# Expert biases as one fp32r pass over stacked high and low parts, and new orders of the work beside the loop

## The chip, the cores and the metric

The kernel runs on 8 cores of one Trainium2 chip; each core takes 8 of the 64 batch entries, and the cores exchange nothing. The metric is device time in microseconds of the slowest core, as a median of runs. Engines are named as in the profile: PE is TensorE, PEld its weight load, DVE is VectorE, ACT is ScalarE, POOL is GpSimd, SP is SyncE.

## The reference, cut to what matters

Input x is (64, 128, 128) and adj (64, 128, 128), all float32. Four residual blocks follow each other:

```python
x = x + _L0_gnn_ref(_layernorm(x), adj, eps, W1, b1, W2, b2)          # h = relu(((1+eps) x + adj x) W1 + b1) W2 + b2
x = x + _L0_ffn_ref(_layernorm(x), Wg, bg, W1, b1, W2, b2)            # 8 experts, hidden 256, top 2, weights 0 or 1
x = x + _L1_gnn_ref(_layernorm(x), adj, W1, b1, W2, b2, fusion_w)     # 5 node groups among the first 25 tokens
x = x + _L1_ffn_ref(_layernorm(x), router_w, w1, b1, w2, b2)          # 8 experts, hidden 128, top 2, softmax weights
# in both ffn blocks:
y = gelu(x @ W1[e] + b1[e]) @ W2[e] + b2[e]
out = sum over e of weight[token, e] * y[token, e]
```

What the change touches is the last term: the sum over e of weight[token, e] * b2[e], a product of a (tokens x 8) matrix with an (8 x 128) one, in both ffn blocks. In layer 0 the weights are 0 or 1; in layer 1 they are two softmax shares of a token.

## The kernel before, in words

Per core the 8 entries of 128 tokens are 8 blocks of 128 x 128. Layer 0 takes them in groups of 2, 4 and 2 blocks (SIZES). Its graph part is agg0 (L810), hid0 in two halves (L820) and x1 (L827). For the ffn a block is layer-normed, transposed (xt, L840) into a high part in fp32r (ScalarE, L409) and the rest (VectorE, L615), scored (L852, L853), and two of eight experts are chosen on VectorE (pick, L618). In layer 1 the first 25 tokens of each block go through the graph part and the 103 others do not, so the tokens are packed anew: two packs of 3 blocks, then one of 2 that holds the 25-token pieces.

The loop runs over STEPS: 48 steps of one group and one expert, steps 0 to 7 for group 0, 8 to 15 for group 1, 16 to 23 for group 2, 24 to 31 and 32 to 39 for the two packs, 40 to 47 for the last. In a step TensorE makes z (W1 times x by three fp32r passes over high and low parts, L775 to L777; two chunks in layer 0, one in layer 1), ScalarE applies gelu (L389), TensorE makes y two steps later (LAG, fp32, L797: two passes for each 128 x 128, so a record is one pass), and VectorE adds weight * y to the sums one step after that (acc, L534). Three z buffers, eight of gelu's output and two of y tie the engines: z of chunk q waits for gelu q - 3, y of step i for acc of step i - 2.

All else is "beside the loop": PE_PLACES, ACT_PLACES and DVE_PLACES name for each engine, in order, which other piece of work stands where, as (name, number, step, part); step -1 is before the loop. An engine carries out its list strictly in order, and POOL_PLACES is GpSimd's list with no loop. These orders are written out by hand. Semaphores see to the data. "stats", "norm" with 0 to 4 are the layer norms: VectorE makes the variance, GpSimd raises it to -0.5 (rstd, L470), VectorE applies it (normed, L587). "norm0" in GpSimd's list adds a bias to x (x_b2_add, L477). "eye" (L597) adds to adj, "split" i makes the high (ScalarE, L442) and low part (VectorE, L713) of piece i of the experts' first weights; z of steps 0, 1 wants piece 0, of steps 2, 3 piece 1, and so on. "warm" k issues WARM[k] bf16 matmuls of 256 columns on zeros (L943) that nothing uses; warm 1 waits for x of group 0 and warm 2 for its rstd.

The bias term, before: the chosen weights of a group (128 tokens x blocks * 8) are transposed on TensorE (rows, L859), copied to SBUF by ScalarE (L419, rows_t, fp32), multiplied on TensorE in fp32 with b2_diag (L868), which holds the (8 x 128) bias once for each block on a diagonal, so that one matmul serves 2, 3 or 4 blocks (256, 384 or 512 columns), and added by VectorE to the sums (b2add, L558). That is done six times: "rows0", "b2mix0", "b2add0" for the three groups, "1" for the two packs, "2" for the last.

SyncE loads, in this order: x and adj of group 0, gnn0, x and adj of group 1, weight pieces 0, 6, 1, x and adj of group 2, pieces 7, 2, 8, 3, 9, then b2_diag, block, middle, pieces 4, 5, late, pieces 10 and 11.

## Time and profile before

| | us |
|---|---|
| median of 3 runs | 132.5 |
| lowest, highest | 131.78, 132.7 |
| the profiled execution, its own time | 132.35 |
| its span (slowest core, core 7) | 130.0 |
| spans of the other cores | 128.2 to 129.4 |

The span runs from the first to the last instruction of a core; what lies around it is in the time too. Starts and lengths in the rows further down are in us from the span's start. An engine's busy time counts its instructions from start to end as the profiler models them; matmuls are pipelined, so a matmul's own length is longer than the distance to the next one, and the chain of waits, which cuts each piece where the next begins, shows the distances.

### The profile page before, as it was taken

Reading aid. Unit: us, or ns where it says so; the run is one execution under the profiler, and the core shown is the slowest. Engines: PE = TensorE matmul, PEld = TensorE weight load, DVE = VectorE, ACT = ScalarE, POOL = GpSimd, SP = SyncE. Lnnn points to the kernel's source line nnn. Section 1 sums busy time; section 2 is a strip of 40 time slices with the busy share of each in tenths; the row PEclk is TensorE's granted clock in tenths of the full one; section 3 lists DMA queues with packets and bytes.
Section 4 is the critical chain, followed back from the end, with each engine's and each line's share of the span. In section 5 each row is a group of like instructions: output and inputs, shape, how many; then the busy total and the mean of one; then the engine's idle time right before and its main releaser. Section 6 shows DMA issues by size and latency. Waiting matters only on the chain.

```text
span 130.0 us, 2492 instructions; the slowest of 8 cores (128.2 to 130.0 us)
## 1 busy us (share of the span) xinstructions
PE 119.5 (92%) x853; PEld 105.5 (81%) x853; DVE 89.4 (69%) x364; ACT 53.2 (41%) x106; POOL 19.8 (15%) x29
## 2 busy tenths in 40 slices
PE   6493899999999999999999999999999999997991
PEld 4282549997996899999999799977899799886880
DVE  0627766999656553835366999879998448899772
...
DMA packets 4563, 7.47 MB, mean 57 GB/s; under 512 B 530, under 2 KB 2600, under 8 KB 4424
## 3 DMA queue, kind: packets, MB, share of 16 engines
...
q8 instruction: 7, 0.11, 0.4%
q10 hardware_dynamic: 144, 0.10, 0.3%
q14 instruction: 4, 0.03, 0.1%
HBM read 6.59 MB, written 0.52 MB: 55 GB/s over the span
## 4 chain that ended last, share of the span: by engine, by line
PE 77%; DVE 10%; issue 6%; DMA 2%; POOL 2%; ACT 1%; DVEq 0%; POOLq 0%
PE y L797 31%; PE z L775 8%; PE z L777 8%; PE z L776 8%; DVE out_r L534 3%; PE pc L909 2%; DMA x_in<-in_x 2%; POOL rstd L470 2%; PE pb L820 2%; PE pc L820 2%; PE pc L827 2%; PE y L943 2%; DVE stats L576 1%; PE pa L868 1%; DVE normed L587 1%
## 5 line engine op out<-in xcount | busy, mean ns | idle before, releaser
L797 PE MATMUL y<-stage,hid 128*128 128x128 f32 x384 | 56.0, 277 | 1.4 <-DVE out_r L534 1.2
L389 ACT ACTIVATE hid<-z,tiny 128x256 f32<-128x256 f32 (+2 forms) x72 | 38.6, 544 | 40.3 <-PE z L777 40.3
L797 PEld LDWEIGHTS y<-stage,hid 128*128 128x128 f32 x384 | 50.6, 191 | 5.2 <-issue 3.6
L775 PE MATMUL z<-xt_hi,w_hi 128*128 128x256 f32 (+2 forms) x72 | 28.9, 402 | 0.0
L534 DVE SCALAR_TENSOR_TENSOR x<-y,chosen,x 128x128 f32<-128x128 f32 x58 | 17.7, 345 | 14.6 <-PE y L797 14.4
L777 PE MATMUL z<-xt_hi,w_lo 128*128 128x256 f32 (+2 forms) x72 | 23.0, 320 | 0.0
L776 PE MATMUL z<-xt_lo,w_hi 128*128 128x256 f32 (+2 forms) x72 | 22.9, 318 | 0.0
L470 POOL TENSOR_TENSOR rstd<-var_eps,pow_half 128x2 f32<-128x2 f32 (+3 forms) x11 | 9.1, 824 | 57.1 <-DVE var_eps L581 57.0
L534 DVE SCALAR_TENSOR_TENSOR out_r<-y,share,out_r 128x128 f32<-128x128 f32 x48 | 13.6, 343 | 3.8 <-PE y L797 3.3
L775 PEld LDWEIGHTS z<-xt_hi,w_hi 128*128 128x128 f32 x72 | 13.8, 191 | 1.7 <-issue 0.9
L777 PEld LDWEIGHTS z<-xt_hi,w_lo 128*128 128x128 f32 x72 | 13.6, 188 | 0.7
L776 PEld LDWEIGHTS z<-xt_lo,w_hi 128*128 128x128 f32 x72 | 13.8, 192 | 0.0
L943 PE MATMUL y<-warm 128*128 128x256 bf16 x55 | 8.8, 315 | 1.1 <-DVE warm L745 1.1
L943 PEld LDWEIGHTS y<-warm 128*128 128x128 bf16 x55 | 5.8, 111 | 3.2 <-DVE warm L745 1.1
L534 DVE SCALAR_TENSOR_TENSOR out_c<-y,share,out_c 128x128 f32<-128x128 f32 x16 | 4.9, 346 | 1.3 <-PE y L797 1.0
L576 DVE BATCH_NORM_STATS2 stats<-x_in 128x6 f32<-128x128 f32 x8 | 1.8, 282 | 5.0 <-DMA x_in<-in_x 5.0
L503 POOL TENSOR_TENSOR fw<-pow_base,fw 128x5 f32<-128x5 f32 x1 | 1.2, 1166 | 25.7 <-DVE fw L720 25.7
L380 ACT ACTIVATE w_hi<-stage 128x512 fp32r<-128x512 f32 x6 | 3.8, 626 | 2.5 <-DMA stage<-in_e_w 2.5
L713 DVE TENSOR_TENSOR w_lo<-stage,w_hi 128x512 fp32r<-128x512 f32 x6 | 4.0, 685 | 0.0
L489 POOL TENSOR_TENSOR power<-pow_base,exponent 128x3 f32<-128x3 f32 (+1 forms) x3 | 2.4, 805 | 8.7 <-DVE exponent L637 8.7
L587 DVE TENSOR_SCALAR normed<-x_in,mean_var,rstd 128x128 f32<-128x128 f32 x8 | 2.7, 390 | 1.4 <-POOL rstd L470 1.4
L810 PE MATMUL pc<-adj,normed 128*128 128x128 f32 x8 | 1.2, 288 | 2.6 <-DVE normed L587 2.6
...
## 6 DMA issues: line engine op xcount, KB each, us to landing
...
```

What stands on the lines that cost most here:

```text
L380: return nc.scalar.activation(dst, src, ACT.Copy)
L389: nc.scalar.activation(hid[:, q % HID_RING, 0:w], z[q % Z_RING][:, 0:w], ACT.Gelu, bias=bias)\
L470: nc.gpsimd.tensor_tensor(rstd[k][:, at], var_eps[k][:, at], pow_half[:, 0:at.stop - at.start], ALU.pow)\
L534: return V.scalar_tensor_tensor(out=to, in0=y[i % Y_RING][rows, j * P:(j + 1) * P], scalar=weights_of[kind][rows, b, e:e + 1], in1=src[row ...
L587: last = V.tensor_scalar(normed[k][:, b, :], src[:, b, :], mean_var[k][:, b, 0:1], rstd[k][:, b:b + 1], ALU.subtract, ALU.mult)
L713: V.tensor_tensor(w_lo[:, at], stage[:, i, :], w_hi[:, at].bitcast(F32), ALU.subtract)\
L775: mm(dst, w_hi[:, cols], xt_hi[kind][:, span], start=True, stop=False)
L776: mm(dst, w_hi[:, cols], xt_lo[kind][:, span], start=False, stop=False)
L777: mm(dst, w_lo[:, cols], xt_hi[kind][:, span], start=False, stop=True).then_inc(s["z_ready"], 1)
L797: last = mm(y[i % Y_RING][:, j * P:(j + 1) * P], hid[:, q % HID_RING, j * P:(j + 1) * P], stage[:, piece, at:at + P], start=(c == 0), stop ...
L820: mm(hid0_bank(n, c)[:, 0:g], g0_w1[:, c * P:(c + 1) * P], agg0_t[:, 0:g], start=True, stop=True)\
L943: mm(y[1][:, 0:2 * P], warm[:, 0:P], warm[:, :], start=True, stop=True)
```

## The change

The bias term is done in fp32r. TERMS = (2, 3) says how many copies of the weights are stacked: in layer 0, where weights are 0 or 1, two copies against the high and low parts of the bias; in layer 1 three copies (high against high, high against low, low against high). The chosen weights are written by VectorE in two or three copies into a tensor padded to 4 blocks of 8, set to zero by GpSimd at the start; the transpose has 64 or 96 columns on its loaded side. ScalarE copies the result, rounded to fp32r; in layer 1 VectorE overwrites the last 32 rows with the remainder. The bias arrives in three copies (96 x 1024 in place of 32 x 1024); ScalarE rounds all of it, VectorE overwrites the middle third with the remainder. The four lists of places are new throughout. The numbers of warm matmuls (WARM) stay.

```diff
+TERMS = (2, 3)
+STACK = PACK * E
...
 PE_PLACES = [
-    ("warm", 0, -1, 0), ("agg0", 0, -1, 0), ("warm", 1, -1, 0), ("hid0", 0, -1, 0), ("hid0_end", 0, -1, 0),
-    ("warm", 2, -1, 0), ("warm", 3, -1, 0), ("x1", 0, -1, 0), ("agg0", 1, -1, 0), ("warm", 4, -1, 0),
-    ("hid0", 1, -1, 0), ("hid0_end", 1, -1, 0), ("warm", 5, -1, 0), ("xt0", 0, -1, 0), ("x1", 1, -1, 0),
-    ("score0", 0, 0, 2), ("warm", 6, 0, 3), ("warm", 7, 1, 3), ("agg0", 2, 2, 1), ("rows0", 0, 2, 2),
-    ("xt0", 1, 3, 0), ("hid0", 2, 4, 0), ("score0", 1, 4, 0), ("hid0_end", 2, 4, 1), ("b2mix0", 0, 4, 1),
-    ("x1", 2, 6, 1), ("rows0", 1, 6, 2), ("b2mix0", 1, 8, 1), ("xt0", 2, 10, 1), ("score0", 2, 11, 2),
...
+    ("warm", 0, -1, 0), ("warm", 1, -1, 0), ("agg0", 0, -1, 0), ("warm", 2, -1, 0), ("hid0", 0, -1, 0),
+    ("warm", 3, -1, 0), ("hid0_end", 0, -1, 0), ("x1", 0, -1, 0), ("warm", 4, -1, 0), ("warm", 5, -1, 0),
+    ("agg0", 1, -1, 0), ("warm", 6, -1, 0), ("hid0", 1, -1, 0), ("hid0_end", 1, -1, 0), ("warm", 7, -1, 0),
+    ("xt0", 0, -1, 0), ("x1", 1, -1, 0), ("score0", 0, 0, 0), ("agg0", 2, 1, 0), ("xt0", 1, 5, 0), ("rows0", 0, 5, 0),
+    ("hid0", 2, 5, 0), ("hid0_end", 2, 6, 2), ("score0", 1, 7, 1), ("x1", 2, 7, 2), ("b2mix0", 0, 8, 1),
...
+    ("rows1", 0, 25, 3), ("b2mix1", 0, 27, 0), ("xt1", 1, 30, 0), ("score1", 1, 31, 3), ("agg1", 0, 32, 2),
+    ("hid1", 0, 33, 0), ("hid1", 1, 33, 0), ("rows1", 1, 33, 0), ("supp_t", 0, 34, 0), ("supp", 0, 34, 3),
+    ("b2mix1", 1, 34, 3), ("conv", 0, 35, 2), ("fuse", 0, 36, 3), ("xt2", 0, 39, 0), ("score2", 0, 39, 3),
+    ("rows2", 0, 42, 0), ("b2mix2", 0, 43, 1),
 ]
 ACT_PLACES = [
...
+    ("agg0", 2, 2, 0), ("split", 3, 3, 2), ("xt0", 1, 4, 0), ("rows0", 0, 5, 2), ("hid0", 2, 5, 2),
+    ("hid0_end", 2, 6, 2), ("b2", 0, 6, 3), ("split", 4, 7, 0), ("rows0", 1, 11, 1), ("split", 5, 11, 3),
...
 DVE_PLACES = [
     ("stats0", 0, -1, 0), ("eye", 0, -1, 0), ("norm0", 0, -1, 0), ("stats0", 1, -1, 0), ("eye", 1, -1, 0),
-    ("gate", 0, -1, 0), ("norm0", 1, -1, 0), ("x1", 0, -1, 0), ("stats0", 2, -1, 0), ("stats1", 0, -1, 0),
-    ("norm1", 0, -1, 0), ("split", 0, -1, 0), ("norm0", 2, -1, 0), ("eye", 2, -1, 0), ("xt0", 0, -1, 0),
-    ("split", 1, -1, 0), ("x1", 1, -1, 0), ("stats1", 1, -1, 0), ("score0", 0, -1, 0), ("norm1", 1, -1, 0),
-    ("split", 2, -1, 0), ("split", 3, 1, 3), ("xt0", 1, 3, 0), ("block", 0, 4, 1), ("score0", 1, 4, 2),
...
-    ("stats3", 1, 26, 2), ("b2add1", 0, 26, 3), ("norm3", 1, 28, 3), ("stats2", 1, 29, 2), ("xt1", 1, 29, 3),
...
+    ("norm0", 1, -1, 0), ("x1", 0, 0, 0), ("split", 0, 0, 0), ("gate", 0, 0, 1), ("stats1", 0, 0, 1),
+    ("norm1", 0, 0, 3), ("stats0", 2, 0, 3), ("xt0", 0, 1, 0), ("eye", 2, 1, 0), ("split", 1, 1, 1),
+    ("norm0", 2, 1, 2), ("x1", 1, 1, 2), ("stats1", 1, 2, 0), ("score0", 0, 2, 3), ("split", 2, 2, 3),
+    ("norm1", 1, 3, 3), ("split", 3, 5, 0), ("xt0", 1, 5, 0), ("block", 0, 6, 2), ("b2", 0, 7, 0), ("x1", 2, 7, 1),
+    ("b2add0", 0, 7, 2), ("stats1", 2, 9, 1), ("norm1", 2, 10, 0), ("score0", 1, 10, 2), ("block_scale", 0, 13, 1),
...
+    ("xt1", 0, 22, 2), ("b2add0", 2, 22, 3), ("split", 5, 22, 3), ("score1", 0, 24, 3), ("rows1", 0, 26, 2),
+    ("stats3", 1, 27, 2), ("b2add1", 0, 27, 3), ("norm3", 1, 29, 1), ("xt1", 1, 30, 3), ("stats2", 1, 31, 1),
+    ("norm2", 0, 31, 2), ("norm2", 1, 31, 3), ("score1", 1, 32, 0), ("hid1", 0, 32, 2), ("hid1", 1, 32, 2),
+    ("rows1", 1, 33, 1), ("b2add1", 1, 34, 2), ("conv", 0, 35, 3), ("x3c", 0, 36, 2), ("stats4", 0, 37, 0),
+    ("norm4", 0, 38, 0), ("xt2", 0, 39, 2), ("score2", 0, 40, 2), ("rows2", 0, 42, 3), ("b2add2", 0, 43, 3),
 ]
...
 POOL_PLACES = [
-    ("stats0", 0, -1, 0), ("stats0", 1, -1, 0), ("norm0", 0, -1, 0), ("norm0", 1, -1, 0), ("stats0", 2, -1, 0),
-    ("stats1", 0, -1, 0), ("stats1", 1, -1, 0), ("norm0", 2, -1, 0), ("stats1", 2, -1, 0), ("degree", 0, -1, 0),
...
+    ("stats0", 0, -1, 0), ("norm0", 0, -1, 0), ("stats0", 1, -1, 0), ("stats1", 0, -1, 0), ("norm0", 1, -1, 0),
+    ("stats0", 2, -1, 0), ("norm0", 2, -1, 0), ("stats1", 1, -1, 0), ("degree", 0, -1, 0), ("stats1", 2, -1, 0),
...
-        b2_diag = sb("b2_diag", [PACK * E, 2, PACK * P])
+        b2_diag = sb("b2_diag", [TERMS[1] * STACK, 2, PACK * P])
+        b2_part = sb("b2_part", [TERMS[1] * STACK, 2, PACK * P], F32R)
...
+        weights = [sb(f"weights{k}", [P, len(BLOCKS[k]), TERMS[min(k, 1)], PACK, E]) for k in range(3)]
+        rows_t = [sb(f"rows_t{k}", [TERMS[min(k, 1)] * STACK, len(BLOCKS[k]), P], F32R) for k in range(3)]
...
             def rows_copy(k, n):
                 act.wait_ge(ex[k]["rows_ps"], n + 1)
-                count = BLOCKS[k][n] * E
-                at = n + (0, GROUPS, GROUPS + PACKS)[k]
-                copy(rows_t[0:count, at, :], bank[k][n][0:count, 0:P]).then_inc(ex[k]["rows_t"], 1)
+                copy(rows_t[k][:, n, :], bank[k][n][0:TERMS[min(k, 1)] * STACK, 0:P]).then_inc(ex[k]["rows_t"], 1)
+
+            def b2_high(_):
+                act.wait_ge(s["b2_loaded"], 16)
+                copy(b2_part[:, :, :], b2_diag[:, :, :]).then_inc(s["b2_hi"], 1)
...
+            for k in range(3):
+                nc.gpsimd.memset(weights[k][:, :, :, :, :], 0.0).then_inc(s["weights_zero"], 1)
             nc.gpsimd.memset(supp_t[:, :, :], 0.0).then_inc(s["supp_t_zero"], 1)
...
-                                    ALU.is_ge).then_inc(ex[0]["rows"], 1)
+                    dve.wait_ge(s["weights_zero"], 1)
+                    V.tensor_tensor(weights[0][:, n, :, 0:g, :], wide(order[0][:, at, :], 1, TERMS[0]),
+                                    wide(sorted_order[0][:, at, 1:2].to_broadcast([P, g, E]), 1, TERMS[0]), ALU.is_ge)\
+                        .then_inc(ex[0]["rows"], 1)
...
+            def rows_rest(k, n):
+                low = slice((TERMS[1] - 1) * STACK, TERMS[1] * STACK)
+                dve.wait_ge(ex[k]["rows_t"], n + 1)
+                V.tensor_tensor(rows_t[k][low, n, :], bank[k][n][low, 0:P], rows_t[k][low, n, :].bitcast(F32), ALU.subtract)\
+                    .then_inc(ex[k]["rows_lo"], 1)
+
+            def b2_rest(_):
+                dve.wait_ge(s["b2_hi"], 1)
+                low = slice(STACK, 2 * STACK)
+                V.tensor_tensor(b2_part[low, :, :], b2_diag[low, :, :], b2_part[low, :, :].bitcast(F32), ALU.subtract)\
+                    .then_inc(s["b2_split"], 1)
...
             def rows_mm(k, n):
-                count = BLOCKS[k][n] * E
                 pe.wait_ge(ex[k]["rows"], n + 1)
-                nc.tensor.transpose(bank[k][n][0:count, 0:P], flat(weights_of[k][:, groups[k][n], :]), ident[:, :])\
+                nc.tensor.transpose(bank[k][n][0:TERMS[min(k, 1)] * STACK, 0:P],
+                                    weights[k][:, n, :, :, :].rearrange("p t b e -> p (t b e)"), ident[:, :])\
                     .then_inc(ex[k]["rows_ps"], 1)
 
             def b2mix(k, n):
-                pe.wait_ge(ex[k]["rows_t"], n + 1)
+                pe.wait_ge(ex[k]["rows_lo" if k else "rows_t"], n + 1)
                 if k == 0 and n == 0:
-                    pe.wait_ge(s["b2_loaded"], 16)
-                mm(bank[k][n][:, 0:width(k, n)], rows_t[0:count, at, :],
-                   b2_diag[0:count, 1 if k else 0, 0:width(k, n)], start=True, stop=True).then_inc(ex[k]["b2_ps"], 1)
+                    pe.wait_ge(s["b2_split"], 1)
+                layer = 1 if k else 0
+                mm(bank[k][n][:, 0:width(k, n)], rows_t[k][:, n, :], b2_part[0:TERMS[layer] * STACK, layer, 0:width(k, n)], start=True, stop=True).then_inc(ex[k]["b2_ps"], 1)
```

## Rows read from the trace of the kernel before

**Rows 1.** The page's head and busy shares, core 7.

```profile
span 130.0 us, 2492 instructions; the slowest of 8 cores (128.2 to 130.0 us)
PE 119.5 (92%) x853; PEld 105.5 (81%) x853; DVE 89.4 (69%) x364; ACT 53.2 (41%) x106; POOL 19.8 (15%) x29
```

**Rows 2.** Busy time by stretch, core 7: PE, PEld, DVE, ACT, POOL, granted clock, DMA.

```profile
22.00:34.00 12.00, 12.00 (x98) 10.91 (x98) 11.31 (x53) 7.73 (x19) 1.70 (x2) 1.00 0.26 84
34.00:46.00 12.00, 12.00 (x84) 10.47 (x83) 6.51 (x24) 6.18 (x13) 1.69 (x2) 1.00 0.01 2
...
90.00:100.00 10.00, 9.87 (x73) 9.28 (x74) 9.52 (x46) 3.71 (x8) 2.41 (x3) 1.00 0.01 2
```

**Rows 3.** Line 775, first and last start: core 5, then core 7.

```profile
L775 PE MATMUL z<-xt_hi,w_hi x72: 280/366/525, 20.7 to 123.9; 128*128 128x256 f32 x40, 128*128 128x512 f32 x16, 128*128 128x384 f32 x16
...
L775 PE MATMUL z<-xt_hi,w_hi x72: 279/366/527, 21.2 to 124.5; 128*128 128x256 f32 x40, 128*128 128x512 f32 x16, 128*128 128x384 f32 x16
```

**Rows 4.** The chain that ended last: start, us on the chain, what.

```profile
15.23 2.08 PE pc L820 x2
17.30 1.30 PE pb L820 x2
...
29.38 0.43 PE pb L820 x2
...
31.58 0.62 PE pa L868 x2
...
40.16 1.05 PE pc L868 x2
...
42.55 0.23 PE z L775
...
82.57 0.18 PE z L775
...
101.32 0.84 PE pa L868 x2
```

**Rows 5.** In order of time: elementwise work on VectorE and ScalarE.

```profile
10.57 0.63 ACT L380 ACTIVATE w_hi<-stage 128x512 fp32r<-128x512 f32 x1 [1.15 <-DMA stage<-in_e_w]
...
16.90 0.68 DVE L713 TENSOR_TENSOR w_lo<-stage,w_hi 128x512 fp32r<-128x512 f32 x1
...
25.86 0.18 DVE L648 TENSOR_TENSOR chosen<-order,sorted_order 128x16 f32<-128x16 f32 x1
```

**Rows 6.** In order of time, core 7, the start: start, us, and idle before.

```profile
0.80 0.52 POOL L494 MEMSET supp_t<- 128x512 f32 x1
...
5.46 0.60 DVE L587 TENSOR_SCALAR normed<-x_in,mean_var,rstd 128x128 f32<-128x128 f32 x2 [0.60 <-POOL rstd L470]
...
11.76 0.72 POOL L477 TENSOR_TENSOR x_in<-x_in,gnn 128x256 f32<-128x256 f32 x1
11.82 1.51 DVE L587 TENSOR_SCALAR normed<-x_in,mean_var,rstd 128x128 f32<-128x128 f32 x4 [0.82 <-POOL rstd L470]
...
13.38 1.16 PE L810 MATMUL pc<-adj,normed 128*128 128x128 f32 x8 [2.59 <-DVE normed L587]
13.41 1.27 POOL L477 TENSOR_TENSOR x_in<-x_in,gnn 128x512 f32<-128x512 f32 x1 [0.93 <-DVE normed L587]
```

**Rows 7.** The stretch from 15 to 16 us, columns as above: core 7, core 5.

```profile
15.00:16.00 1.00, 0.94 (x2) 0.50 (x2) 0.50 (x4) 0.17 (x1) 0.83 (x2) 0.50 1.00 296
...
15.00:16.00 1.00, 0.78 (x8) 0.46 (x6) 0.93 (x6) 0.60 (x1) 0.90 (x2) 1.00 0.94 309
```

**Rows 8.** In order of time, core 5: agg0 of group 1.

```profile
14.18 0.49 PE L810 MATMUL pc<-adj,normed 128*128 128x128 f32 x2 [1.74 <-DVE normed L587]
```

**Rows 9.** In order of time, TensorE in step 0, core 7.

```profile
22.41 0.83 PE L943 MATMUL y<-warm 128*128 128x256 bf16 x6
23.00 0.36 PE L775 MATMUL z<-xt_hi,w_hi 128*128 128x256 f32 x1
```

**Rows 10.** The list of waits, core 7: engine, line, releaser, us, times, longest.

```profile
PE y L797 <- DVE out_r L534: 1.2, 3, 0.6
```

43 lines of the change are left out of this document (18 added, 25 removed), and 26 rows, old and new, of tables (ACT_PLACES, DVE_PLACES, PE_PLACES, POOL_PLACES).

## Prediction

> **What bounds the kernel now.** I read the page's head first, then the table by stage, then the first and last matmul of the loop on each core, then the chain of waits, and last the start in order of time. The head [rows 1]: one profiled execution, spans from 128.2 to 130.0 us by the core, TensorE busy for 92% and no other engine for more than 69%. Its own time is 132.35 us, so 2.35 us lie around the span; the median of the three runs shown is 132.5, so this execution stands for them. The table by stage [rows 2]: from 22 to 46 us and beyond TensorE is busy all of the time, at 90 to 100 for 9.87 of 10. The rows of line 775 by core [rows 3]: the first weight matmul of the loop begins at 20.7 us on core 5 and 21.2 on core 7, the slowest, and the last one 103.2 or 103.3 us later on both (123.9 and 124.5). So the kernel is a start whose length varies by core, and a loop plus tail of one length everywhere, set by TensorE's list of work. An instruction taken off TensorE inside the loop is worth its full time, unless VectorE is already the one waited for there.
>
> VectorE is nearly that in two places [rows 2]: busy for 11.31 of 12 us at 22 to 34, and for 9.52 of 10 at 90 to 100. At 34 to 46 it is half idle.
>
> **The change, part by part.**
>
> *The six bias matmuls (L868).* Each is now a pair of fp32 passes. The chain shows what a pair takes from start to end [rows 4]: 0.62 us for 256 columns (at 31.58 and two more), 1.05 for 512 (at 40.16), 0.84 for 384 (at 101.32 and one more of the same form). Sum: 3 x 0.62 + 1.05 + 2 x 0.84 = 4.59 us. After the change each is one fp32r pass, as those of L775 to L777 are: 0.23 us for 512 columns (at 42.55) and 0.18 for 384 (at 82.57) [rows 4]; for 256 I take half of 512's, 0.12. Sum: 3 x 0.12 + 0.23 + 2 x 0.18 = 0.95 us. Gain 3.64, used as 3.6. What no row shows is an fp32r pass over 64 or 96 rows. Two fp32 passes of 256 columns over all 128 rows take 0.43 us (L820 at 29.38, [rows 4]), the bias pair over 16 rows takes 0.62, so about 0.1 us a pass is a toll of the low operand or of the switch. If it stays on each of the six, the gain is 3.0; if what it does to the neighbour goes too (another 0.1 each) it is 4.2. Below that I bound by the case that the pass doesn't run at fp32r's rate: half of the columns' time saved, 2.1 us.
>
> *The transposes (L859).* Same count, same 128 moving columns; only the loaded side grows from 16, 24 or 32 columns to 64 or 96. Loads run beside the pass before them, so I take nothing; if each stood in the open for as long as one pass of 128 columns (0.11, a quarter of four passes of y in 0.44), it were 6 x 0.1 = 0.6.
>
> *Added on VectorE.* rows_rest three times on 32 x 128: an operation on 16 columns takes 0.18 there [rows 5], one on 128 somewhat more, so some 0.2 each and 0.6 us, two of them between steps 26 and 33 and one at 42. b2_rest once, 32 x 1024 from two SBUF inputs: twice L713's 0.68 for 512 [rows 5], 1.36 us, in step 7. The weights' last operation writes two or three copies of 16 to 32 columns: 0.02 each. *On ScalarE:* b2_high, 1024 columns, at most twice L380's 0.63 [rows 5], 1.2 us, behind the gelu of chunk (6, 1). There TensorE can go three chunks ahead (Z_RING), and a chunk of 256 columns takes it 0.80 us, so 2.4 us; gelu 0.47 plus 1.2 plus the next gelu 0.47 is 2.1, and fits. Cover gone, it costs 1.2. *On GpSimd:* three memsets of 192, 192 and 96 columns; the one of 512 takes 0.52 [rows 6], so 0.5 us together, in idle time that lasts until the first rstd after 4 us: hidden. *On SyncE:* the b2_diag transfer grows by 256 KB, about 0.85 us at the 300 GB/s that the page's slices show there; behind it in the queue stand block, middle, pieces 4, 5, late and pieces 10, 11. None is used within 5 us of its landing except block, moved from step 4 to step 6. 0.
>
> *The start.* First, GpSimd. Now the bias add of group 0 (L477) stands behind the rstd of group 1 and begins at 11.76, when that rstd ends; VectorE begins the four normed operations of group 1 at 11.82, and they take 1.51 us, while two alone take 0.60 [rows 6], so four would take 1.1 to 1.2. That is 0.4 us on the way to agg0 of group 1 at 13.38, on every core. In the new order this add comes before the rstd of group 1, in GpSimd's idle time after 6.1: the 0.4 goes. But the add of group 1 (1.27 us) now stands behind stats1 of group 0, and will begin just as VectorE wants norm1 of group 0. An add of 0.72 held VectorE for 0.4; one of 1.27 would hold it for 0.4 + 0.55 = 0.95. I put this chain at: normed0 to 12.9, x1 add 0.41, split 0.68, gate 0.17, stats1 0.9 (15.05), rstd 0.7, held 0.95, normed 0.6: 17.3. TensorE wants it for xt0 at 13.0 + 0.9 + copy 0.9 + twice 0.86 + warm 0.64 = 17.15. So 0.4 is won and some 0.2 given back at xt0: net -0.2 (bounds -0.4 and +0.4).
> The row shows four operations 0.4 us longer than their count asks for, beside an add that ends at 12.48 [rows 6]. The Trainium skill, page "SBUF — State Buffer", section "Who interferes with whom", says that VectorE's two-port modes, which tensor_scalar can enter, and GpSimd take a shared port pair for a whole instruction, and the second to ask is held until the first ends. The trace agrees in kind, but its 0.4 is less than the 0.66 that were left of the add. By that rule taken whole, the new collision holds VectorE for 1.2 in place of 0.95, and the start comes 0.25 us later.
>
> Second, TensorE's clock on the slowest core. On core 7 the granted clock falls to 0.50 (1.2 GHz) in the stretch from 15 to 16 us [rows 7]; before it fell TensorE had stood idle for 2.59 us in front of agg0 of group 1 [rows 6]. Core 5 was idle for 1.74 there [rows 8], and its L820 ran on at 1.00 (15 to 16 us, [rows 7]). The passes of L820 at the low clock take 2.08 and 1.30 us of chain against 0.43 for 256 columns, so 0.86 for 512 at the full one [rows 4]: (2.08 - 0.86) + (1.30 - 0.86) = 1.66 us lost on core 7. The new order puts warm 4 and 5 (10 matmuls, 1.1 us) into this idle time, which leaves 2.59 - 0.4 - 1.1 = 1.1 us. So I take the clock as kept, and core 5, late only because its x arrived late, as the slowest: first z at 20.7 - 0.2 = 20.5, and 20.4 for an x that comes as on most cores, against 21.2. Gain 0.8 (bounds: 0 if the clock falls somewhere all the same, 1.2).
>
> *warm 6 and 7 leave steps 0 and 1.* There they stand in TensorE's list with nothing waiting: warm 6 begins at 22.41 and the z behind it at 23.00 [rows 9]; warm 7 stands in step 1 in the same way. 2 x 0.59, less a little for the switch of operand type that the z pays anyhow: 1.1 us (bounds 1.0 and 1.2).
>
> *The new order in steps 0 to 8.* What replaces them is a wait for VectorE. Now the choice of group 0 ends at 26.04 [rows 5], 4.8 us after the first z, and splits and norm1 stand between it and acc 0. In the new order, from 0.3 us before the first z on, VectorE has to do, by the lengths that the same work has now: eye 0.48, split 0.68, norm0 0.6, x1 0.69, stats1 1.5, the choice 2.35, split 2 0.68, acc 0 0.6. That puts split 2 at about 6.7 and acc 0 at 7.4 us after the first z; TensorE's list reaches z of step 4 (wants split 2) at 5.9 and y of step 2 (wants acc 0) at 6.8. I take 0.8 us of stall here (bounds 0.2 and 1.8). Behind step 3 I find both rings with slack: block and b2_rest, 3 us together, stand where TensorE has hid0, score0, x1 of 2.2 us and its two y buffers.
>
> *Steps 24 to 33 and 36 to 43.* TensorE's y waits for VectorE's out_r three times, for 1.2 us together [rows 10]. The new order puts stats3 and b2add behind acc 24, so the wait behind step 24 goes; but VectorE's total of side work doesn't fall, it grows by rows_rest, and the bias matmul near 87 is 0.66 us shorter than before it: I give back 0.6 of the gain (bounds 0 and 2.0). The last bias matmul, at 120.44, lies where the chain runs through TensorE: full gain.
>
> **Sum.** Against the profiled execution: -0.8 start, -1.1 warm, +0.8 early stall, -3.6 bias matmuls, +0.6 given back: -4.1. 132.35 - 4.1 = 128.25; I say 128.2 us, a span of 125.9.
>
> **Rivals.**
> A. VectorE takes the place: it is at 94% in 22 to 34 and 95% in 90 to 100 [rows 2]. Then the early stall is 1.8 and 2.0 are given back: -4.1 + 1.0 + 1.4 = -1.7, 130.6 us. For it: these shares. Against it: the half of 34 to 46 in which VectorE is idle, where the dearest of the six bias matmuls lies.
> B. The low-height fp32r pass runs at fp32's rate (nothing like it is in the rows): 2.1 in place of 3.6, 129.7 us. Against it: nothing in the rows ties the rate to the rows of the operand.
> C. A core's clock falls at the start all the same (idle time left before agg0, or a core whose weights come early): +0.8 to +1.6, 129.0 to 129.8 us.
> D. Slower than before: b2_rest and the two rows_rest stand in front of acc in VectorE's strict order. If VectorE sets the end through the loop, nothing taken off TensorE counts, and 1.36 + 0.6 = 2.0 us come on top, less 0.8 for the start: 132.35 + 1.2 = 133.6. It decides once TensorE waits at y in steps 7 to 10, so once acc 4 is done later than z of step 8. VectorE's 6.51 of 12 at 34 to 46 [rows 2] speaks strongly against it.
> E. The change doesn't do what it says: the wider transposes and loads take up 0.6 and the toll of 0.1 a pass stays: 129.4.
>
> A hint that the passes of 64 and 96 rows are safe is in the Trainium skill, page "TensorE: Matmul & The Clock Gate", part 2: the row count of the contraction doesn't matter to the time, only the columns do. By it alone rival B would fall out. The trace agrees only in part: the 16-row pair of L868 takes 0.62 and the 128-row pair of L820 0.43 for the same 256 columns [rows 4].
>
> **Chances.** Forecast (127.2 to 129.2) 0.62; A 0.15; C 0.10; B 0.05; E 0.05; D 0.03. The range that leaves out no more than 2 in 10 reaches from 126.6 (a gain of 4.2, an early stall of 0.2 and nothing given back would be 126.4) to 130.6, which is A. About 1% is what a measurement of this kernel can tell from no change: 131.2 and below is faster. A third of A, its worst, lies above it, and D: faster 0.92, within 1% 0.05, slower 0.03.
>
> **What would show it.** Right: L868 as six single matmuls, 0.12 to 0.25 apart from the next; first z no later than 20.6 on every core and no row at 0.50 clock between 10 and 20 us; first to last z near 99.9 us in place of 103.2 (-1.1 + 0.8 - 3.6 + 0.6); VectorE held once for over 1 us at norm1 of group 0. Wrong: first to last z of 101 or more (A), pairs of bias matmuls or 0.3 us for 256 columns (B), 1.2 GHz in the start of the slowest core (C), idle time in front of y in steps 7 to 10 (D).

## The result, and the profile after

The changed kernel takes 128.25 us (median of 4 runs, 128.12 to 128.46) beside 132.6 for the kernel before on the same chip (4 runs, 131.78 to 133.19): a ratio of 0.9677, with a 95% interval from 0.9624 to 0.9731. The profiled execution took 128.12 us, 4.2 less than the one of before; 1.8 us of it lie around the span, against 2.35 before.

The head of the page and the busy shares answer to [rows 1]:

```profile
span 126.3 us, 2494 instructions; the slowest of 8 cores (125.2 to 126.3 us)
...
PE 115.9 (92%) x847; PEld 104.9 (83%) x847; DVE 92.1 (73%) x368; ACT 53.6 (42%) x107; POOL 20.3 (16%) x32
```

TensorE is busy for 3.6 us less, VectorE for 2.7 more. The first weight matmul of the loop (now L803) on core 5 and on core 6, the slowest, against [rows 3]:

```profile
L803 PE MATMUL z<-xt_hi,w_hi x72: 279/364/501, 19.8 to 120.1; 128*128 128x256 f32 x40, 128*128 128x512 f32 x16, 128*128 128x384 f32 x16
...
L803 PE MATMUL z<-xt_hi,w_hi x72: 280/364/501, 20.1 to 120.5; 128*128 128x256 f32 x40, 128*128 128x512 f32 x16, 128*128 128x384 f32 x16
```

From here on "the loop" is the time from the first of these starts to the last. It is 100.3 us on each of the eight cores, 2.9 less than the 103.2 of before. Since it is the same on all cores of a profile to within 0.1 us, it separates kernels whose medians differ by less than their runs scatter. The rest, on the slowest core: the first z at 20.15 in place of 21.25 (on all cores 19.1 to 20.2, before 19.5 to 21.2), and 5.8 us behind the last z in place of 5.5. So the span is shorter by 1.1 + 2.9 - 0.3 = 3.7.

The table by stage against [rows 2], and the stretch from 15 to 16 us against [rows 7], core 6:

```profile
22.00:34.00 12.00, 12.00 (x104) 11.89 (x103) 10.15 (x39) 9.56 (x23) 2.02 (x2) 1.00 0.38 132
34.00:46.00 12.00, 12.00 (x80) 10.67 (x80) 8.25 (x37) 5.41 (x9) 0.70 (x1) 1.00 0.02 5
90.00:100.00 10.00, 9.56 (x71) 9.11 (x70) 9.25 (x39) 3.55 (x8) 2.41 (x3) 1.00 0.00 1
...
15.00:16.00 1.00, 0.97 (x6) 0.49 (x4) 0.45 (x4) 0.98 (x2) 0.40 (x1) 1.00 0.98 338
```

TensorE does not wait at all from 22 to 46 us, the granted clock is 1.00 (2.4 GHz) where core 7 had 0.50 (1.2 GHz), and from 90 to 100 us TensorE now idles for 0.44 us, against 0.13 before. In order of time (start, us, and the idle time before), the places that the prediction speaks of; the first five answer to [rows 6], the row at 23.99 to L643 of before, and the last three have no like in it:

```profile
7.65 0.72 POOL L488 TENSOR_TENSOR x_in<-x_in,gnn 128x256 f32<-128x256 f32 x1 [1.79 <-DMA gnn<-in_gnn]
...
12.51 1.11 DVE L600 TENSOR_SCALAR normed<-x_in,mean_var,rstd 128x128 f32<-128x128 f32 x4 [0.92 <-POOL rstd L481]
...
13.67 1.16 PE L838 MATMUL pc<-adj,normed 128*128 128x128 f32 x8 [1.44 <-DVE normed L600]
...
16.27 1.27 POOL L488 TENSOR_TENSOR x_in<-x_in,gnn 128x512 f32<-128x512 f32 x1
16.33 1.54 DVE L600 TENSOR_SCALAR normed<-x,mean_var,rstd 128x128 f32<-128x128 f32 x2 [0.81 <-POOL rstd L481]
...
23.99 0.17 DVE L656 SCALAR_TENSOR_TENSOR order<-exceeds,ranked 128x16 f32<-128x16 f32 x1
...
92.00 1.28 DVE L600 TENSOR_SCALAR normed<-x2c,mean_var,rstd 128x128 f32<-128x128 f32 x2
92.17 1.03 POOL L494 TENSOR_TENSOR out_r<-x_full,normed 128x384 f32<-128x384 f32 x1
...
93.33 0.92 PE L916 MATMUL pb<-norm_tok,normed 100*128 100x256 f32 x3 [0.44 <-DVE normed L600]
```

GpSimd's add of group 0 (7.65) no longer meets the four normed operations (1.11 us in place of 1.51). Its add of group 1 (16.27) meets the next two: 1.54 us where two alone take 0.60. And a third meeting, at 92 us, is new: 1.28 us, and TensorE stands in front of L916. The first bias matmul (now L895), with the weight loads (PEld) beside it, and the first one of layer 1:

```profile
36.63 0.18 PEld L895 LDWEIGHTS pa<-b_part,rows_t 64*128 64x128 f32 x1
36.63 0.38 PE L895 MATMUL pa<-b_part,rows_t 64*128 64x256 f32 x1
36.94 0.19 PEld L803 LDWEIGHTS z<-xt_hi,w_hi 128*128 128x128 f32 x1
36.94 0.50 PE L803 MATMUL z<-xt_hi,w_hi 128*128 128x512 f32 x1
...
84.32 0.45 PE L895 MATMUL pa<-b_part,rows_t 96*128 96x384 f32 x1 [0.18 <-DVE rows_t L685]
84.43 0.37 PEld L825 LDWEIGHTS y<-stage,hid 128*128 128x128 f32 x2
84.60 0.27 PE L825 MATMUL y<-stage,hid 128*128 128x128 f32 x1
```

Each is one pass, and behind the first the next matmul starts 0.31 us behind it, not 0.12. From start to the next start the six take 0.31, 0.42 and 0.31 us (layer 0, 64 rows, 256, 512 and 256 columns) and 0.28, 0.26 and 0.21 (layer 1, 96 rows, 384, 384 and 256 columns): 1.8 us, where by the same measure the six pairs of before took 4.6. In the list of waits, one row answers to [rows 10]:

```profile
PE y L825 <- DVE out_r L547: 1.1, 2, 0.6
```

### The profile page after: what moved, and what is told of

Read it like the earlier page. It is cut to its first block, busy times and chain, and to the rows that moved or that the text cites. A ratio compares the mean times of both kernels' runs of the same rounds, so it can differ in the third digit from the quotient of the medians.

```text
span 126.3 us, 2494 instructions; the slowest of 8 cores (125.2 to 126.3 us)
## 1 busy us (share of the span) xinstructions
PE 115.9 (92%) x847; PEld 104.9 (83%) x847; DVE 92.1 (73%) x368; ACT 53.6 (42%) x107; POOL 20.3 (16%) x32
## 3 DMA queue, kind: packets, MB, share of 16 engines
q1 hardware_dynamic: 4472, 7.49, 20.5%
## 4 chain that ended last, share of the span: by engine, by line
PE 68%; DVE 17%; DMA 6%; issue 3%; ACT 2%; POOL 1%; SPq 1%; DVEq 0%
PE y L825 28%; PE z L803 8%; PE z L805 7%; PE z L804 7%; DMA x_in<-in_x 6%; DVE out_r L547 3%; DVE normed L600 2%; PE pc L935 2%; DVE stats L589 2%; PE pc L855 2%; DVE x L547 2%; PE pb L848 1%; POOL rstd L481 1%; DVE x_core L547 1%; PE y L969 1%
## 5 line engine op out<-in xcount | busy, mean ns | idle before, releaser
L825 PE MATMUL y<-stage,hid 128*128 128x128 f32 x384 | 55.3, 276 | 2.0 <-DVE out_r L547 1.1
L803 PE MATMUL z<-xt_hi,w_hi 128*128 128x256 f32 (+2 forms) x72 | 28.8, 401 | 0.0
L547 DVE SCALAR_TENSOR_TENSOR x<-y,weights,x 128x128 f32<-128x128 f32 x58 | 17.6, 346 | 8.4 <-PE y L825 8.1
L803 PEld LDWEIGHTS z<-xt_hi,w_hi 128*128 128x128 f32 x72 | 13.8, 192 | 0.4 <-issue 0.2
L547 DVE SCALAR_TENSOR_TENSOR out_r<-y,weights,out_r 128x128 f32<-128x128 f32 x48 | 13.8, 343 | 0.1
L969 PEld LDWEIGHTS y<-warm 128*128 128x128 bf16 x55 | 6.4, 118 | 3.4 <-DVE warm L773 1.1
L547 DVE SCALAR_TENSOR_TENSOR out_c<-y,weights,out_c 128x128 f32<-128x128 f32 x16 | 4.9, 347 | 1.2 <-PE y L825 1.0
L600 DVE TENSOR_SCALAR normed<-x,mean_var,rstd 128x128 f32<-128x128 f32 x8 | 3.2, 457 | 0.8 <-POOL rstd L481 0.8
L592 DVE BATCH_NORM_AGGREGATE mean_var<-stats 128x2 f32<-128x6 f32 x26 | 3.0, 163 | 0.4
```

The costliest lines, as they stand in the source:

```text
L547: return V.scalar_tensor_tensor(out=to, in0=y[i % Y_RING][rows, j * P:(j + 1) * P], scalar=weights[kind][rows, n, 0, j, e:e + 1], in1=src[ ...
L600: last = V.tensor_scalar(normed[k][:, b, :], src[:, b, :], mean_var[k][:, b, 0:1], rstd[k][:, b:b + 1], ALU.subtract, ALU.mult)
L803: mm(dst, w_hi[:, cols], xt_hi[kind][:, span], start=True, stop=False)
L825: last = mm(y[i % Y_RING][:, j * P:(j + 1) * P], hid[:, q % HID_RING, j * P:(j + 1) * P], stage[:, piece, at:at + P], start=(c == 0), stop ...
L969: mm(y[1][:, 0:2 * P], warm[:, 0:P], warm[:, :], start=True, stop=True)
```

## Experiments

All carry the loop's length, which is the sharper measure, and a ratio to the kernel before, with its 95% interval in square brackets. The ratio goes by the kernel before as it ran beside them, on another chip for each batch: its median was 132.1 us beside e1, e2, e3 and e5, 131.8 beside e4 and e6 to e8, and 132.8 beside e9 to e12. The theory after the first result: TensorE's work sets the loop, so the gain is TensorE work taken away (bias matmuls, warm matmuls) less new waits for VectorE, and the start gains by a collision avoided and a clock kept. The rivals: the new orders alone do it, or the stack alone.

**The two halves apart.** First the new orders with the two fp32 passes kept, then the stack in the old orders, its new steps put in where they first can stand.

The first is the kernel before with the four lists of the change, without the stack's steps. The second is the changed kernel with the four lists of before, and these edits in them (ScalarE's list, VectorE's, TensorE's, VectorE's again):

```diff
+    ("b2", 0, 5, 0),
...
+    ("b2", 0, 6, 0), ("rows1", 0, 26, 2), ("rows1", 1, 33, 0), ("rows2", 0, 42, 1),
...
-    ("b2mix0", 0, 4, 1),
+    ("b2mix0", 0, 7, 3),
...
-    ("b2add0", 0, 7, 3),
+    ("b2add0", 0, 8, 0),
```

> The new orders with the bias term as before (fp32, two passes, 16 to 32 rows). Theory: the bias matmuls are on the path in the new orders too. After the change six of them stand 0.31 us (256 columns), 0.42 (512) and some 0.37 (384) from the next matmul, together 2.1, in place of 4.6; so this kernel takes 128.25 + 2.5 less what b2_rest and rows_rest cost (0 to 0.8): 130.0 to 130.7, first to last z 102 to 102.8. Rival: VectorE sets the loop in the new orders and hides the bias matmuls: 128.2 to 129.0, first to last z below 101.

> The stacked fp32r bias term with the orders of before (the new small operations put in where they fit, the first bias matmul moved from step 4 to 7). Theory: 2.5 us less of TensorE, less 0.3 to 1.0 for VectorE's additions: 130.5 to 131.0, first to last z 101.2 to 101.6; start as before. Rival: eaten by VectorE: 132.0 or more, first to last z 102.8 or more.

Measured: orders alone 130.52 us, ratio 0.9896 [0.9859, 0.9933], loop 102.3; stack alone 130.81, ratio 0.9925 [0.9886, 0.9964], loop 102.5. So -0.9 and -0.7, and together -2.9. The stack is worth 2.0 us on the new orders and 0.7 on the old ones, though it takes the same work off TensorE. The first came as its theory said; of the second the time did (130.5 to 131.0), but not the loop, for which 101.2 to 101.6 was expected. The slowest core of the stack alone shows what eats it (in order of time):

```profile
85.10 0.26 ACT L388 ACTIVATE rows_t<-pa 96x128 fp32r<-96x128 f32 x1
85.68 0.29 DVE L685 TENSOR_TENSOR rows_t<-pa,rows_t 32x128 fp32r<-32x128 f32 x1
...
86.02 0.44 PE L895 MATMUL pa<-b_part,rows_t 96*128 96x384 f32 x1 [0.66 <-DVE rows_t L685]
...
88.86 0.91 PE L825 MATMUL y<-stage,hid 128*128 128x128 f32 x6 [0.68 <-DVE out_r L547]
```

The bias matmul now waits for VectorE's subtraction, which is queued behind the accumulations of the step; two chunks later a y waits for VectorE too. By the starts of its matmuls TensorE pauses for 0.83 and 0.84 us in these places, where the kernel before has 0.2 and 0.5, and for some 0.7 behind the next bias matmul of layer 1, where that has nothing. A later place in TensorE's list alone was tried against them:

```diff
-    ("b2mix1", 0, 26, 3),
+    ("b2mix1", 0, 27, 1),
...
-    ("b2mix1", 1, 33, 1),
+    ("b2mix1", 1, 34, 1),
```

> The stack without the new orders (which gave 102.5 us from the first z to the last, 0.7 less than before, though its bias matmuls are 2.8 us shorter), with one more edit: TensorE's two bias matmuls of layer 1 stand later, from step 26 to 27 and from step 33 to 34. In the stack alone TensorE stood 0.83 us at step 26, where the bias matmul waits for VectorE's new subtraction (rows_rest, queued behind four accumulations), 0.84 us for out_r behind it, and 0.75 us in front of the second bias matmul or behind it. Theory: the stack brings its own wait in the old places, and a later place takes it away: at least 1.0 of these 2.4 us go, first to last z 101.5 or less, ratio 0.985. Rival, VectorE is the bound from 84 to 100 us whatever the places: the waits move behind the new places, 102.3 to 102.5, ratio 0.992.

Measured: loop 102.7 to 102.8, ratio 0.9907 [0.9870, 0.9944]. The theory (101.5 or less) fell, and the loop is even 0.2 us longer than the stack's alone. TensorE is 1.0 us ahead of that kernel at step 27 and has lost it by step 29: the wait has gone to the y behind the bias matmul.

```profile
90.16 0.91 PE L825 MATMUL y<-stage,hid 128*128 128x128 f32 x6 [1.43 <-DVE out_r L547]
```

With the stack in the old orders VectorE sets the pace from 84 to 92 us, and moving only who waits for it doesn't help. What the new VectorE list does otherwise there (stats3 and b2add1 a step later, behind the accumulation) was not tried alone.

**The warm matmuls.** The kernel before, with TensorE's start as in the change (warm 4 and 5 ahead of agg0 of group 1, none in steps 0 and 1); then the same with rows0 of group 0 from step 2 to 4 in TensorE's and ScalarE's lists, and its bias matmul from step 4 to 6.

```diff
-    ("agg0", 1, -1, 0), ("warm", 4, -1, 0),
+    ("warm", 4, -1, 0), ("warm", 5, -1, 0), ("agg0", 1, -1, 0), ("warm", 6, -1, 0),
...
-    ("score0", 0, 0, 2), ("warm", 6, 0, 3), ("warm", 7, 1, 3),
+    ("score0", 0, 0, 2),
```

```diff
-    ("rows0", 0, 2, 2),
...
-    ("b2mix0", 0, 4, 1),
+    ("rows0", 0, 4, 2),
...
+    ("b2mix0", 0, 6, 3),
```

> The kernel before with only the warm matmuls moved as in the change (6 and 7 out of steps 0 and 1, 4 and 5 into the idle time ahead of agg0 of group 1). Theory: first to last z 102.1 (1.1 less), no core at half clock between 10 and 20 us, first z of the slowest core 20.7: time 130.8 to 131.2. Rival: in steps 0 and 1 they only filled waits for VectorE: first to last z 102.9 or more, time 131.7 to 132.2.

> The kernel before with the warm matmuls moved as in the change, and now also the transposes of the first choice (rows0 of group 0, L859) moved from step 2 to step 4 in TensorE's and ScalarE's lists, and the bias matmul behind them from step 4 to 6. Moving the warm matmuls alone put TensorE 0.98 us ahead by step 2 and lost all of it in front of rows0 at step 3. Theory: that place was the only thing in the way; first to last z 102.2 to 102.4 in place of 103.2, ratio 0.988 to 0.992. Rival, VectorE's old order is what is late: its choice of group 0 ends at 26.0 and its first accumulation begins only at 28.2, so TensorE's y of step 2 or 3 or the z that wants split 3 waits in place of rows0; first to last z 103.0 to 103.2, ratio 0.997 as with the warm matmuls alone.

Measured: e3_warm loop 103.2, ratio 0.9966 [0.9919, 1.0013]; e10_warm_rows0 loop 103.5 to 103.6, ratio 1.0042 [1.0008, 1.0076]. In the first, TensorE is 0.98 us ahead by step 2, and loses 0.99 at rows0:

```profile
26.58 0.28 PE L859 MATMUL pa<-tiny,chosen 128*16 128x128 f32 x1 [0.86 <-DVE chosen L648]
```

With rows0 out of the way the wait stands one place on, at the transposes of normed of group 1, which VectorE computes right behind the choice:

```profile
28.30 0.66 PE L840 MATMUL pc<-tiny,normed 128*128 128x128 f32 x4 [1.10 <-DVE normed L587]
```

The theories for both fell; the rival was right for the first, and mild for the second. In the old orders the warm matmuls fill a wait for VectorE. That they would cost their 1.1 us in the new orders, where VectorE's list has been brought forward too, is argued and not shown: no run puts warm 6 and 7 back into those.

**The collision at the start.** One edit to the kernel before, in GpSimd's list:

```diff
-    ("stats0", 0, -1, 0), ("stats0", 1, -1, 0), ("norm0", 0, -1, 0),
+    ("stats0", 0, -1, 0), ("norm0", 0, -1, 0), ("stats0", 1, -1, 0),
```

And two to the changed kernel, in GpSimd's list and in TensorE's:

```diff
-    ("stats1", 0, -1, 0), ("norm0", 1, -1, 0),
+    ("norm0", 1, -1, 0), ("stats1", 0, -1, 0),
...
-    ("warm", 5, -1, 0), ("agg0", 1, -1, 0),
+    ("warm", 5, -1, 0), ("warm", 7, -1, 0), ("agg0", 1, -1, 0),
...
-    ("hid0_end", 1, -1, 0), ("warm", 7, -1, 0),
+    ("hid0_end", 1, -1, 0),
```

> The kernel before with one edit: GpSimd's bias add of group 0 (0.72 us) ahead of the rstd of group 1 and no longer behind it. Theory, the hold of 0.4 us of VectorE's normed at 11.8 us is the collision: the four normed operations of group 1 take 1.1 us in place of 1.5, TensorE's idle time in front of agg0 of group 1 falls by 0.4, and the first z comes 0.4 us earlier on every core; first to last z stays at 103.2, since TensorE's list is the same; ratio to before 0.997, or 0.99 if with the shorter idle time the cores that fell to half clock keep it. Rival: the collision only moves, the add of group 1 (1.27 us) comes at another time and holds another step; no change, 1.00.

> The changed kernel with two edits at the start. GpSimd's bias add of group 1 (1.27 us at 16.27) goes ahead of the rstd of stats1 0, so that it runs at about 13.6 to 14.9 us, and the 6 warm matmuls of warm 7 (0.66 us in front of the xt0 transposes at 18.00) go in front of agg0 of group 1, where TensorE is idle for 1.44 us. Theory: normed of group 0 is no longer held (0.6 in place of 1.54 us) and is done at 16.9, so the transposes can begin at 17.35, and the first z comes 0.6 us earlier on every core; first to last z stays at 100.3 or gains 0.2 at most back; time 0.5 to 0.6 us less, ratio 0.963. Rival: the add now holds VectorE's x add and split at 13.5 to 14.5, stats1 is late by 0.5 or more, and the first z gains 0.2 or less. Second rival: VectorE's chain of work for steps 0 to 3 doesn't start earlier, so the 0.6 comes back as a wait of TensorE in steps 1 to 4 (first to last z 100.9).

Measured, e4_add_early: loop 103.2, ratio 0.9969 [0.9938, 0.9999]. The four normed operations take 1.11 or 1.12 us on every core, against 1.51 or 1.52 on every core before: the collision was the whole of those 0.4 us. The first z comes at 18.7 to 20.5. e8_start: loop 100.3, ratio 0.9705 [0.9661, 0.9750], no gain. Core 2, its slowest:

```profile
13.20 1.27 POOL L488 TENSOR_TENSOR x_in<-x_in,gnn 128x512 f32<-128x512 f32 x1 [1.23 <-DVE normed L600]
13.36 1.65 DVE L741 TENSOR_TENSOR w_lo<-stage,w_hi 128x512 fp32r<-128x512 f32 x1
...
16.80 0.60 DVE L600 TENSOR_SCALAR normed<-x,mean_var,rstd 128x128 f32<-128x128 f32 x2 [0.82 <-POOL rstd L481]
```

normed is free (0.60), and the split in front of it is held instead: 1.65 us where it took 0.68. normed ends at 17.40, with the first z at 19.64; on core 1 of e6_after_again, the changed kernel unedited, it ends at 17.32 and the first z comes at 19.61. The first rival was right: the collision only changed its victim. The Trainium skill, page "SBUF — State Buffer", section "Who interferes with whom", says that an instruction of VectorE with two inputs in SBUF contends with one of GpSimd that reads SBUF; the trace agrees, by those 0.97 us on a tensor_tensor of two SBUF tiles.

**The clock at the start.** The fourteen profiles fall in two halves. Seven have the new order of TensorE's start and the new lists of VectorE and GpSimd (after, e1, e5 to e9): on none of their 56 cores does one of the stretches 4 to 8, 8 to 10, 10 to 13, 13 to 19 and 19 to 24 us show less than 0.93 of the full clock. The other seven have the old start, or the new one on TensorE alone: on 14 of 56 cores it stood at 0.50 for a part of 7 to 19 us. Two of them are in e3_warm, with TensorE's new order: cores 1 and 7, with 1.82 and 2.08 us of idle time in front of agg0 of group 1; core 3 with 1.71 kept it. Core 5 of e4_add_early fell with 2.10. In the changed kernel the longest such wait is 1.44 (13.67, above). So both parts of the new start serve: the warm matmuls alone leave 1.8 to 2.1 on some cores. The length of that wait doesn't decide alone, though: core 3 of e2_stack waited for 2.56 us there and kept the full clock. And six of the 14 falls come earlier, at 7.3 to 7.7 us, with or behind the first long wait of the kernel (1.9 to 3.2 us in front of matmuls at 6.0 to 7.3 us); they don't delay the first z to be seen (18.7 us on core 7 of e4_add_early, which fell at 7.7, as early as any core of that run).

The other executions, which give the mean clock of each core, bear this out. A core that fell in a profile has a mean granted clock of 0.982 to 0.987 over its span. Of the kernel before, 139 of 464 cores lie below 0.99 in the 58 executions that the ratios compare with; of the seven kernels with the new start 2 of 336, and of the changed kernel itself none of 80. One of the two is core 0 in an execution of e8_start, which took 129.18 us where the others took 127.56 to 128.16: rarer, not ruled out.

**The height of the operand.** The changed kernel with the layer-0 stack filled up with zeros to 128 rows (and layer 1 too); and the kernel before, two fp32 passes kept, over 128 rows in place of 16, 24 and 32.

```diff
-        b2_part = sb("b2_part", [TERMS[1] * STACK, 2, PACK * P], F32R)
+        b2_part = sb("b2_part", [4 * STACK, 2, PACK * P], F32R)
...
-        weights = [sb(f"weights{k}", [P, len(BLOCKS[k]), TERMS[min(k, 1)], PACK, E]) for k in range(3)]
+        weights = [sb(f"weights{k}", [P, len(BLOCKS[k]), 4, PACK, E]) for k in range(3)]
```

```diff
-        b2_diag = sb("b2_diag", [PACK * E, 2, PACK * P])
+        b2_diag = sb("b2_diag", [P, 2, PACK * P])
...
+            nc.gpsimd.memset(rows_t[:, :, :], 0.0).then_inc(s["rows_zero"], 1)
...
-                count = BLOCKS[k][n] * E
+                count = P
```

> The changed kernel with the stack filled up to 128 rows by a fourth copy of zeros, so that the bias matmuls and the transposes use all rows and columns of the array. Theory: the 0.19 us by which a bias matmul lasts longer than its columns is the price of a partial height; it goes to 0.08 as for z: 256 columns 0.20 from the next, time 0.5 to 0.7 us less. Rival: it belongs to the wait or to the switch of operand type around it, whatever the height: distances and time as in the changed kernel within 0.2 us.

> The kernel before with its two fp32 passes kept, but over 128 rows in place of 16, 24 and 32 (the rows behind them are zeros on both sides; the b2_diag transfer grows by 384 KB). Nothing else differs. Theory, the low operand is what costs, on the pass itself and on its neighbours: a pair of 256 columns from start to start of the next takes 0.44 us in place of 0.62, 384 columns 0.66 in place of 0.84, 512 columns 0.88 in place of 1.05, the predecessor 0.11 in place of 0.205 and the z behind 0.24 in place of 0.34; six times 0.18 plus up to six times 0.2, some of it swallowed by waits behind 84 us: first to last z 101.1 to 102.0 in place of 103.2, ratio 0.985 to 0.99. Rival, the row count does not matter and the 0.1 a pass is the price of the switch between operand types: distances as before, 103.2, ratio 1.00.

Measured: e5_rows128 127.37 us, ratio 0.9660 [0.9587, 0.9734], loop 99.4; e11_pair128 129.83 us, ratio 0.9797 [0.9756, 0.9838], loop 101.6. The first bias matmul of e5_rows128, then of e11_pair128:

```profile
35.96 0.19 PEld L895 LDWEIGHTS pa<-b_part,rows_t 128*128 128x128 f32 x1
35.98 0.36 PE L895 MATMUL pa<-b_part,rows_t 128*128 128x256 f32 x1
36.07 0.19 PEld L803 LDWEIGHTS z<-xt_hi,w_hi 128*128 128x128 f32 x1
36.19 0.40 PE L803 MATMUL z<-xt_hi,w_hi 128*128 128x512 f32 x1
```

```profile
30.68 0.59 PE L870 MATMUL pa<-b_diag,rows_t 128*128 128x256 f32 x2
30.90 0.19 PEld L777 LDWEIGHTS z<-xt_hi,w_hi 128*128 128x128 f32 x1
30.93 0.47 PE L777 MATMUL z<-xt_hi,w_hi 128*128 128x256 f32 x1
31.23 0.28 PE L778 MATMUL z<-xt_lo,w_hi 128*128 128x256 f32 x1
```

Compare the loads with those of the changed kernel above. Over 128 rows the next weight load (36.07) begins 0.12 us ahead of its matmul, beside the pass in front of it. Over 64 rows the load and its matmul begin together, at 36.63 and again at 36.94: neither load ran ahead. From the start of the last y to the second z pass, with the bias pass and the first z pass between, it takes 0.85 us over 64 rows (36.43 to 37.28) and 0.47 over 128 (35.96 to 36.42). So the height costs nearly 0.4 us a place. At 96 rows the load behind runs ahead again (0.18 us before its matmul, from 84.43), and over 128 rows the three places of layer 1 take what they take over 96: 0.28, 0.26 and 0.21 us. The Trainium skill, page "TensorE: Matmul & The Clock Gate", part 2, section "Step-by-step: what each phase is for", says that TensorE pulls a weight load ahead of running matmuls where the row groups don't conflict or the background buffer is the target, and that a load's own time goes by its columns, not its rows. The rows bear out both: the loads run ahead over 128 rows, and a load takes 0.18 us over 64 rows and 0.19 over 128. What the height changes here is when the load starts, and the place is 0.4 us dearer all the same.

In the kernel before, the first pair (16 rows, core 7) shows that the change of height counts:

```profile
31.51 0.29 PEld L868 LDWEIGHTS pa<-b_diag,rows_t 16*128 16x128 f32 x2 [0.33 <-issue]
31.52 0.69 PE L868 MATMUL pa<-b_diag,rows_t 16*128 16x256 f32 x2
...
32.14 0.19 PEld L775 LDWEIGHTS z<-xt_hi,w_hi 128*128 128x128 f32 x1 [0.33 <-issue]
32.14 0.39 PE L775 MATMUL z<-xt_hi,w_hi 128*128 128x256 f32 x1
```

From 128 rows to 16 and back to 128 the load starts with its matmul (31.5 and 32.14). Between the two passes over 16 rows it does run ahead: both loads are done at 31.80, and the second pass starts at 31.84. Even so the first pass takes 0.32 us to the next start where one over 128 rows takes 0.22 (e11_pair128, at 72 us), so the late loads are not the whole of the price. Why 64 rows have it and 96 do not is not settled by these runs.

With the two fp32 passes the price is the same: in e11_pair128 five of the six places are 0.39 us shorter each, from the start in front of the pair to the second start behind it, and the one at 87 us is 0.19 shorter, where the pair waits: 2.1 us in sum, of which 0.5 come back as waits further on. In e5_rows128 it is three places, 1.2 us, of which 0.3 come back. The loop of e11_pair128 is 1.6 us shorter than before, with the passes and the orders of before: more than half of the 2.9. Its time is shorter by more, 2.7 us by the ratio; the rest lies outside the loop and its cause is open. The time of e5_rows128 alone is not told from the changed kernel's, as their intervals overlap; its loop is, by 0.9 us.

**The collision at 92 us, and all together.** The changed kernel again as a yardstick, then with GpSimd's residual add of the second pack back in its old place, then that with the 128 rows.

```diff
 e7_res_early and e9_rows_res (POOL_PLACES)
-    ("stats2", 1, -1, 0), ("res1", 1, -1, 0),
+    ("res1", 1, -1, 0), ("stats2", 1, -1, 0),
```

> The changed kernel itself, unedited, as the yardstick for the two kernels beside it. It should stand at 0.968 of the kernel before, first to last z 100.3 us. A chip that gives its x or weights at another time may move the first z by some tenths.

> The changed kernel with GpSimd's residual add of the third group of layer 1 (L494, 1.03 us at 92.17) put back ahead of the rstd in front of it. In the changed kernel VectorE's two normed operations (L600) begin at 92.00 and take 1.28 us in place of some 0.66, and TensorE stands 0.60 us in front of L916. Theory, the collision at the shared port costs TensorE that wait: the add runs at about 89 us, normed takes 0.6 to 0.7 us, the wait in front of L916 is 0.1 or less, first to last z falls from 100.3 to 99.7, and the time by 0.6 us, ratio to before 0.963. Rival, VectorE is the bound from 84 to 100 us and the wait only moves on: normed is short, but the next y or the rows1 transposes wait as much longer, first to last z stays at 100.2 to 100.3. Second rival: at 89 us the add collides with VectorE's out_r and xt_lo work and makes it slower, 100.3 or more.

> The changed kernel with both edits that paid alone: the layer-0 stack filled up with zeros to 128 rows (first to last z 99.4 in place of 100.3) and GpSimd's residual add of the third group of layer 1 ahead of the rstd (99.6 in place of 100.3). Theory, they lie in different stretches (steps 8 to 20, and step 33) and add up: first to last z 98.7 us, 1.6 us less than the changed kernel, time about 126.1 us, ratio to before 0.956. Rival, work taken off TensorE by the first comes back as a wait for VectorE in 67 to 100 us: 99.1 to 99.4, ratio 0.961.

Measured: e6_after_again 127.67 us, ratio 0.9674 [0.9640, 0.9707], loop 100.3, first z at 18.7 to 19.6; e7_res_early 127.23, ratio 0.9649 [0.9615, 0.9684], loop 99.6; e9_rows_res 126.99 us, ratio 0.9583 [0.9547, 0.9618], loop 98.7 to 98.8. e7_res_early, core 1:

```profile
88.28 1.01 POOL L494 TENSOR_TENSOR out_r<-x_full,normed 128x384 f32<-128x384 f32 x1 [1.54 <-DVE normed L600]
...
91.50 0.60 DVE L600 TENSOR_SCALAR normed<-x2c,mean_var,rstd 128x128 f32<-128x128 f32 x2
...
92.23 1.05 PE L916 MATMUL pb<-norm_tok,normed 100*128 100x256 f32 x4
```

The add runs 3.5 us earlier after the first z, normed takes 0.60, L916 doesn't wait, and the loop is 0.7 shorter on all eight cores, all of it in step 33. By the time alone this kernel, too, is not told from the changed one. Together with the rows the loop is 1.6 shorter than the change's, which is the sum of the two, as expected; the time expected was 126.1 us, 0.9 less than measured, on a chip on which the kernel before took 1 us more. The last kernel is faster than both given ones; its interval lies just below that of the changed kernel.

## Why the prediction came out, and where it missed

The forecast was 128.2 us with a span of 125.9; the median is 128.25 and the span 126.3. The total fits better than the steps do, since misses of both signs cancel.

- *The bias matmuls.* Predicted 3.6; the distances show 2.8 (4.6 to 1.8), and about 0.6 more at the neighbours (0.2 at each of three places whose loads run ahead now): 3.4. The size is nearly right and its make-up isn't. The one pass was priced as it is over 128 rows, 0.12 us for 256 columns, and that holds there (0.23 from y over the bias pass to z, of which the y is 0.11), so rival B, fp32's rate, is out. Over 64 rows it costs 1.2 us more in three places. So the sign named for a right forecast, distances of 0.12 to 0.25, was missed in five of six places, and B's own sign, 0.3 us for 256 columns, stood there twice without B: 512 columns over the same 64 rows take 0.42, only 0.11 more, which is fp32r's rate. What the text called a toll of 0.1 a pass, of the low operand or of the switch, is settled by e11_pair128: it is the low operand, and it reaches the neighbours.
- *Warm 6 and 7.* Predicted 1.1, as work with nothing waiting. That fits the new VectorE list (all new orders together gain 0.9), and it is worth 0 without it (e3_warm, e10_warm_rows0). The row of TensorE showed them back to back, but behind them stood a wait for the choice that they were covering: the term can hold only because another edit had brought VectorE forward, and its size there was not measured apart.
- *The early stall.* Predicted 0.8; there is none. The terms came to 7.4 us from the first z to the end of acc 0. In the trace VectorE's list from eye of group 2 to the end of acc 0 goes from 19.17 to 25.78, that is to 5.6 us after the first z. It began 1.0 us before the first z and not 0.3, and it holds 1.0 less. Half of that is a collision in the duration that was reused: in the choice taken from [rows 5], L643 had been held by a GpSimd add and took 0.71, against 0.17 now. The other half is that lengths were added up which overlap (eye, 0.48 from 19.17, and the split that follows at 19.56). The kernel before, core 7:

```profile
24.80 0.72 POOL L477 TENSOR_TENSOR x_in<-x_in,gnn 128x256 f32<-128x256 f32 x1
24.84 0.71 DVE L643 SCALAR_TENSOR_TENSOR order<-exceeds,ranked 128x16 f32<-128x16 f32 x1
```

- *Given back later.* Predicted 0.6. The pauses of TensorE of over 0.12 us in the loop sum to 3.25 us before and 4.9 after (without the three of 0.19 behind the matmuls over 64 rows, which are counted above): 1.7. Of these 0.6 are the collision at 92 us, which was not foreseen, and which e7_res_early took away. The others stand mostly between steps 20 and 30, the largest in front of the first bias matmul of layer 1 (0.35, it waits for rows_rest, 0.29 us a time and not 0.2) and of a y (0.83, where it was 0.49). The early stall and this term together were put at 1.4 and are 1.7.
- *The start.* Predicted 0.8, measured 1.1 on the slowest core. The 0.4 of normed of group 1 is as said; so is the hold of norm1 (0.94 us, estimated 0.95). The clock stays up on all cores. Only the reason was too narrow: TensorE's warm matmuls were credited with it, and a core fell both with them alone (e3_warm) and with the earlier normed alone (e4_add_early).
- *Not in the sum:* 0.3 us more behind the last z, and 0.5 less around the span.

For the loop: -1.1 warm, -3.4 bias matmuls and neighbours, +1.7 waits is -2.8, against 2.9 measured and 3.3 predicted. Rival A (VectorE takes over) asked for 101 or more and is out for this kernel, but it is what happened in e2_stack. D is out: no y waits in steps 7 to 10. C did not come about in any profile of the new start, nor in any execution of the changed kernel. The rule of the Trainium skill by which a collision lasts for the whole of GpSimd's instruction (page "SBUF — State Buffer", section "Who interferes with whom") was 0.25 us dearer; here the holds took 0.94 us of the 1.21 that were left of the add, and 0.97 of 1.11 for the split of e8_start, so the rule holds in kind and the estimate was nearer.
